# A window-attention block on eight cores: values of both images in one 128-row stationary block, score maxima by four 32-row tiles, first norm earlier in the feed-forward, input bias on ScalarE

### What is the reference?

```python
# x: (8, 64, 256, 256); windows of 8x8 tokens, 4 heads of 16 channels
xn = layernorm(x_hw, norm1_g, norm1_b)
qkv = windows(xn) @ qkv_w + qkv_b
attn = softmax(q @ k^T * hd**-0.5 + bias)          # 64 x 64 per window and head
x_hw = x_hw + merge(attn @ v) @ proj_w + proj_b
xn = layernorm(x_hw, norm2_g, norm2_b)
ffn = gelu(xn @ ffn_w1 + ffn_b1) @ ffn_w2 + ffn_w2_b
x_hw = x_hw + ffn + depthwise_conv3x3(x_hw) + dw_b
# layer 1
lf = tanh(batchnorm(mean(x) @ conv_w.T))            # per image: 8 groups x 9 taps
low = sum over 3x3 patches of x * lf
out = (low * (inside_all + 1) - inside_all * gap) * lamb_l + x * (lamb_h + 1)
```

### What does the change do?

- Values: the stationary block of a window and head now holds both images, on 128 rows and 64 columns, with zeros where rows of one image meet columns of the other. An octet takes 32 matmuls where it took 64.
- Maxima: the score banks are first filled with the bias alone, then four more matmuls, each on a 32-row tile, add the maxima. The maxima are brought by 8 small transfers in place of 4.
- First norm: for tile T+2 its rows, squares, statistics, root and turned rows all come earlier in the feed-forward of tile T; its spreads are issued in pairs around the first values of the next attention part, and VectorE applies them there.
- The four last guards move ahead of the feed-forward; q, k and v banks change; most convolution taps move behind the second norm's application (CUT 12 to 13).
- The input bias is added by ScalarE at the end of the feed-forward, not by GpSimd.

Setup code is left out of this diff.

```diff
--- before.py
+++ after.py
...
@@ -43,7 +43,7 @@
 HALF_TAPS = 2 * len(TAPS)
 
 HALF_BANK = BANK // 2
-CUT = 12
+CUT = 13
 MAX_UNIT = 64.0
 ACC_LAST_ROW, ACC_SEAM = TILES, TILES + 1
 COLS = 10
@@ -72,9 +72,13 @@
     last, count = [None] * 8, {"squared": 0, "ln_read": 0}
     for n, event in enumerate(order):
         by = "squared" if event[0].startswith("mean") else "ln_read"
-        late = event[0] == "scale1" and event[1] > 0
-        ahead = event[0] == "mean1" and event[1] > 1
-        place = 1 if late else 4 + event[2] % 2 if ahead else event[2] % 2 + (6 if by == "squared" and event[2] < 2 else 0)
+        first, k = event[0] == "mean1", event[2]
+        if by == "ln_read":
+            place = k % 2
+        elif first:
+            place = 4 + k % 2 if event[1] > 1 else (6, 7, 0, 1)[k]
+        else:
+            place = (2, 3, 6, 7)[k]
         number[event], bank[event] = n, place
...
                   for i in range(ORING)]
-        band = v[:].rearrange("p w j e -> p (w j e)")[:, 0:G * 3 * 64].rearrange("p (g j m) -> p g j m", g=G, j=3)
+        band = v[:].rearrange("p w j s e -> p (w j s e)")[:, 0:G * 3 * 64].rearrange("p (g j m) -> p g j m", g=G, j=3)
 
         spread_sh, spread_c, spread_l = z2[0:64, 0:128], z2[0:64, 128:192], z2[0:G * K2, 192:192 + G * K2]
...
         m_bank = s_bank
-        qk_banks = (s_bank, s_bank, o_bank, s_bank)
-        v_banks = (stat_bank, stat_bank, proj_bank, proj_bank)
+        qk_banks = (s_bank, o_bank, s_bank, o_bank)
+        v_banks = (stat_bank, stat_bank, stat_bank, proj_bank)
         f_banks = (3, 6, 7, 2)
         y_dram = nc.dram_tensor("y_scratch", [128, HROWS, IMG], F32, kind="Internal").ap()
 
 
-        names = """const_loaded strip_loaded bias_loaded bias_mm bias_pick prep_mm prep_ev dve_chain dve_prep bn_root bn_var flush_chain pool_prep ready
...
@@ -288,18 +296,19 @@
                 else:
                     sp.dma_start(edge_above[lower, :], x1_of(t)[upper, WS + 1, :]).then_inc(S["seam_x"], 16)
 
-            def max_rows(g):
+            def bring_max(g):
 
 
                 sp.wait_ge(S["max_copied"], g + 1)
-                for s in range(2):
-                    for cross in range(2):
-                        p0, c0 = 64 * (s ^ cross) + 32 * cross, 4096 * cross
-                        sp.dma_start(bias_max[64 * s + 63:64 * s + 64, c0:c0 + 4096].rearrange("p (a t) -> p a t", t=128),
-                                     mx_t[p0:p0 + 32, :]).then_inc(S["max_in"], 16)
+                for b in range(4):
+                    cross, hp = b // 2, b % 2
+                    for s in range(2):
+                        p0 = 64 * (s ^ cross) + 32 * cross + 16 * hp
+                        sp.dma_start(max_rows[32 * b + s:32 * b + s + 1, :].rearrange("p (a t) -> p a t", t=128),
+                                     mx_t[p0:p0 + 16, :]).then_inc(S["max_in"], 16)
 
             load_x(1)
-            max_rows(0)
+            bring_max(0)
             for t in range(TILES):
                 if t in (0, LAST):
...
@@ -407,17 +416,9 @@
                 pool.wait_ge(S["pool_step"], n + 5)
                 tt(rstd3[:, :, 4:6], whole, zero, add).then_inc(S["rstd_ready"], 1)
 
-            def residual_input(t):
-                pool.wait_ge(S["ln_read"], NORM_READ["scale1", t, NCH - 1])
-                nc.gpsimd.tensor_tensor(x_ring[t % 2], x_ring[t % 2], b_p[:, 0:1].broadcast_to([128, TOK]),
-                                        ALU.add).then_inc(S["xb_ready"], 1)
-
             root(0)
-            residual_input(0)
             root(1)
             for t in range(TILES):
-                if t < LAST:
-                    residual_input(t + 1)
                 power(second_norm(t), "pow_ready")
                 if t + 2 < TILES:
...
@@ -505,10 +503,14 @@
             def project_qk(g, k):
 
 
-                pe.wait_ge(S["ln_read"], NORM_READ["scale1", g, NCH - 1 if g else max(k, 1)])
-                if k in (1, 3):
-                    pe.wait_ge(S["q_ready"], 8 * g + 2 * (1 if k == 1 else 2))
-                    pe.wait_ge(S["k_ready"], 4 * g + (1 if k == 1 else 2))
+                pe.wait_ge(S["ln_read"], NORM_READ["scale1", g, NCH - 1])
+                if g and k >= 2:
+                    pe.wait_ge(S["squared"], NORM_READ["mean2", g - 1, 2 * k - 3])
+                elif g and k:
+                    pe.wait_ge(S["o_step"], 3 * OCTS * g - 2)
+                elif k >= 2:
+                    pe.wait_ge(S["q_ready"], 2 * k - 2)
+                    pe.wait_ge(S["k_ready"], k - 1)
                 for part in range(2):
                     for cross in range(2):
                         for s, h in halves():
@@ -520,8 +522,10 @@
                 last.then_inc(S["qk_mm"], 1)
 
             def project_v(g, k):
-                if k % 2:
+                if k:
                     pe.wait_ge(S["v_ready"], 4 * g + k)
+                if g and k == 3:
+                    pe.wait_ge(S["var_ready"], second_norm(g - 1))
                 for w8 in range(8):
                     for s, h in halves():
                         last = mm(ps[h, v_banks[k], 64 * w8:64 * w8 + 64], z1[h, 8 * k + w8, :], w_v[h, :],
@@ -559,17 +563,21 @@
 
 
                 if o == 0:
-                    pe.wait_ge(S["max_in"], 4 * 16 * (T + 1))
+                    pe.wait_ge(S["max_in"], 8 * 16 * (T + 1))
                     if T:
                         pe.wait_ge(S["gelu_done"], 16 * T)
-                for cross in range(2):
-                    for hp in range(2):
-                        b = 2 * cross + hp
-                        if o:
-                            pe.wait_ge(S["exp_done"], 16 * T + 4 * (o - 1) + b + 1)
-                        c0 = 4096 * cross + 1024 * o + BANK * hp
-                        mm(ps[:, s_bank + b, :], twice[:], bias_max[:, c0:c0 + BANK], start=True, stop=False,
-                           skip_group_check=True)
+                        if T < LAST:
+                            pe.wait_ge(S["var_ready"], first_norm(T + 1))
+                for b in range(4):
+                    if o:
+                        pe.wait_ge(S["exp_done"], 16 * T + 4 * (o - 1) + b + 1)
+                    mm(ps[:, s_bank + b, :], twice[:], bias_s[:, 2 * (b % 2):2 * (b % 2) + 2, :].rearrange(
+                        "p h n -> p (h n)").unsqueeze(1).broadcast_to([128, 4, 128]), start=True, stop=False,
+                       skip_group_check=True)
+                for b in range(4):
+                    mm(ps[:, s_bank + b, :], pick_max[32 * b:32 * b + 32, :],
+                       max_rows[32 * b:32 * b + 32, BANK * o:BANK * o + BANK], start=False, stop=False,
+                       skip_group_check=True)
                 for w4 in range(4):
                     for cross in range(2):
                         w = 8 * o + 4 * cross + w4
@@ -593,14 +601,13 @@
                         pe.wait_ge(S["o_step"], 3 * (OCTS * T + o - 1) + 1)
                     elif T == 0:
                         pe.wait_ge(S["squared"], NORM_READ["mean1", 1, 1])
-                    elif more:
-                        pe.wait_ge(S["var_ready"], first_norm(T + 1))
                     for w8 in range(8):
-                        for j in range(NH):
-                            weights = prob[:, o % 2, 2 * (w8 // 4) + j % 2, :].rearrange("p (w h n) -> p w h n", w=4, h=2)
-                            for s, h in halves():
-                                last = mm(ps[32 * j:32 * j + 32, o_bank + s, 64 * w8:64 * w8 + 64],
-                                          v[h, 8 * o + w8, j, :], weights[h, w8 % 4, j // 2, :], start=True, stop=True)
+                        for hp in range(2):
+                            weights = prob[:, o % 2, 2 * (w8 // 4) + hp, :].rearrange("p (w h n) -> p w h n", w=4, h=2)
+                            for h2 in range(2):
+                                last = mm(ps[64 * h2:64 * h2 + 64, o_bank + hp, 64 * w8:64 * w8 + 64],
+                                          v[:, 8 * o + w8, 2 * h2 + hp, :, :].rearrange("p s e -> p (s e)"),
+                                          weights[:, w8 % 4, h2, :], start=True, stop=True)
                     last.then_inc(S["pv_mm"], 1)
 
                 def project(o):
@@ -609,8 +616,8 @@
                     pe.wait_ge(S["o_ready"], OCTS * T + o + 1)
                     if o:
                         pe.wait_ge(S["x1_ready"], 4 * T + o)
-                    elif T == 0:
-                        pe.wait_ge(S["squared"], NORM_READ["mean1", 1, 2])
+                    elif more:
+                        pe.wait_ge(S["ln_read"], NORM_READ["scale1", T + 1, 2])
                     else:
                         pe.wait_ge(S["f_ready"], 4 * T - 1)
                     mm(ps[:, proj_bank, :], w_p, o_sb[:, o % 2, :], start=True, stop=True).then_inc(S["proj_mm"], 1)
@@ -626,31 +633,33 @@
                     norm_centre("mean1", 1, 0, lambda k: x_chunk(1, k))
```

(207 more changed lines are left out.)

56 lines of the change are left out of this document (23 added, 33 removed).

### What does the profiler show before the change?

How to read it: one execution, slowest core, us unless ns; L and a number is a source line. 1 busy time by engine, 2 the same in 40 slices (tenths; PEclk the granted TensorE clock), 3 DMA queues, 4 the chain that set the end, 5 groups by cost and what they waited for, 6 DMA issues and landing times.

```text
span 1494.2 us, 45914 instructions; the slowest of 8 cores (1481.4 to 1494.2 us)
## 1 busy us (share of the span) xinstructions
PE 1116.9 (75%) x20718; PEld 542.6 (36%) x20796; DVE 1034.3 (69%) x1451; ACT 718.1 (48%) x1138; POOL 273.4 (18%) x151
## 2 busy tenths in 40 slices
PE   1466978696868788786888796878787878764973
PEld 0234343434333333334343434343434334412321
DVE  3234778777877676777778676878777777776843
ACT  0232636363636455454455453646363645444655
POOL 0212121313122222222212021131312122010000
PEclk9977989899999989899889798989898888966997
DMA  2000000000000000001010100000000000076996
GB/s 78 1 3 12 23 3 30 28 30 31 31 31 30 31 29 30 31 3 59 3 59 2 59 2 31 31 31 30 31 30 31 30 31 2 32 167 146 250 266 162
DMA packets 46646, 72.54 MB, mean 49 GB/s; under 512 B 7788, under 2 KB 42228, under 8 KB 42484
## 3 DMA queue, kind: packets, MB, share of 16 engines
q1 hardware_dynamic: 42764, 52.67, 13.1%
q10 hardware_dynamic: 3688, 16.93, 2.9%
HBM read 34.84 MB, written 33.62 MB: 46 GB/s over the span
## 4 chain that ended last, share of the span: by engine, by line
PE 50%; DVE 18%; issue 10%; POOL 7%; SPq 6%; ACT 4%; DMA 2%; ACTq 1%; another core or an unknown queue 1%; DVEq 0%; POOLq 0%
PE ps L668 8%; PE ps L681 7%; POOL rstd L392 7%; PE ps L579 6%; PE ps L602 5%; PE ps L571 5%; PE ps L516 4%; PE ps L478 4%; SPq L353 4%; DVE z L1199 3%; PE ps L542 3%; PE ps L616 2%; DVE mx L1081 2%; DVE f L1100 2%; DVE z L1151 2%
## 5 line engine op out<-in xcount | busy, mean ns | idle before, releaser
L392 POOL TENSOR_TENSOR rstd<-var,half_neg 128x32 f32<-128x32 f32 x32 | 188.6, 5892 | 650.0 <-DVE var L1061 650.0
L871 ACT ACTIVATE rows_in<-ps 128x512 f32<-128x512 f32 x256 | 132.2, 603 | 209.0 <-PE ps L579 209.0
L919 ACT ACTIVATE rows_in<-ps,hidden 128x512 f32<-128x512 f32 x256 | 156.6, 687 | 131.8 <-PE ps L668 131.4
L817 ACT ACTIVATE rows_in<-ps,vecs,qmask 128x512 f32<-128x512 f32 x128 | 99.6, 778 | 210.8 <-PE ps L516 210.8
L1081 DVE TENSOR_REDUCE mx<-ps 128x8 bf16<-128x512 f32 x256 | 164.5, 684 | 47.3 <-PE ps L548 46.8
L1100 DVE SCALAR_TENSOR_TENSOR rows_in<-rows_in,channels 128x1024 f32<-128x1024 f32 x128 | 184.4, 1441 | 3.9
L1100 DVE SCALAR_TENSOR_TENSOR f<-x,channels,f 128x1024 f32<-128x1024 f32 x128 | 183.5, 1441 | 3.3
L1199 DVE STREAM_TRANSPOSE z<-ps 128x1024 f32<-128x1024 f32 x64 | 79.9, 1248 | 127.5 <-PE ps L602 126.4
L668 PE MATMUL ps<-z,w 64*128 64x512 f32 x512 | 153.8, 727 | 6.9 <-DVE z L1151 6.9
L602 PE MATMUL ps<-rows_in,v 64*32 64x64 f32 x8192 | 110.6, 239 | 55.3 <-issue 49.7
L571 PE MATMUL ps<-bias_max,twice 128*128 128x512 f16 x256 | 80.1, 443 | 76.7 <-issue 56.0
(11 more groups left out here) (196 smaller groups left out, 1401.5 us busy)
## 6 DMA issues: line engine op xcount, KB each, us to landing
rows_out<-in_x SPq DMA_DIRECT2D x16, 1024.0 KB, 5.7
out<-rows_out SPq DMA_DIRECT2D x56, 192.0 KB
rows_in<-y_scratch SPq DMA_DIRECT2D x10, 1024.0 KB, 9.6
y_scratch<-f ACTq DMA_DIRECT2D x8, 1024.0 KB, 5.0
y_scratch<-rows_in ACTq DMA_DIRECT2D x7, 1024.0 KB, 5.1
rows_in<-y_scratch SPq DMA_DIRECT2D x3, 896.0 KB, 15.8
rows_in<-y_scratch SPq DMA_DIRECT2D x3, 768.0 KB, 16.9
out<-rows_out SPq DMA_DIRECT2D x28, 60.0 KB
```

What stands on the lines that cost most here:

```text
L392: return tt(rstd[:], var[:], half_neg[:], ALU.pow).then_inc(S[signal], 1)
L871: actf(prob[:, o % 2, b, :], ps[:, s_bank + b, :], ACT.Exp).then_inc(S["exp_done"], 1)
L919: actf(hid[:, k % 2, j, :], ps[:, f_banks[j], :], ACT.Gelu, bias=b_1[:, j // 2:j // 2 + 1]).then_inc(S["gelu_done"], 1)
```

### How fast was the old version?

| what | value |
|---|---|
| time, median of 3 runs | 1540.51 us (1493.21 to 1581.56) |
| time of the profiled execution | 1496.04 us, span 1494.2 us |
| spans of the 8 cores | 1481.4 to 1494.2 us |
| mean granted TensorE clock of the cores | 0.874 to 0.888 |
| PE busy | 1116.9 us, 75% |
| DVE busy | 1034.3 us, 69% |
| ACT busy | 718.1 us, 48% |
| POOL busy | 273.4 us, 18% |
| chain that ended last, by engine | PE 50%, DVE 18%, issue 10%, POOL 7%, SP queue 6%, ACT 4% |
| L556, once in a tile (16 times) | first at 92.1 us, last at 1268.0 us |
| granted clock, 573.0 to 581.5 us | 1.00 |
| granted clock, 581.5 to 585.5 us | 0.72 |
| granted clock, 585.5 to 597.7 us | 0.81 |
| granted clock, 630.0 to 638.0 us | 0.72 |

### Did it help?

The kernel now needs 6.3% less time.

The changed kernel took 1399.86 us (median, 1398.57 to 1492.1) against 1516.88 us before (median, 1493.21 to 1581.56). In some runs the cores of one die, or of both, show a lower granted clock and take some per cent longer, and every ratio in this document leaves these runs out. The ratio is 0.9372, 95% interval 0.9345 to 0.9399: 6.3% less. The profiled execution has a span of 1397.5 us; the page of before gave 1494.2.

The account below looks back on a forecast made before the run. TensorE's order was taken to bound the 16 tiles at 78.4 us each; gains of 11.5 us less costs of 3.6 and 1.2 made 6.7 us a tile, 107 us off 1494, about 1390, taken as 1395; no range, adverse case 1534 us.

Parts of the forecast that it names:

- the hole ahead of the first scores with its clock loss: Attention part, before L571: the earlier first norm should remove most of the 4.37 us wait and about 2.5 us clock loss, 5 us.
- the one ahead of the q projection: Attention part, before the next q projection: of the 3.46 us wait for the norm's last application, 3 us should go.
- half of the idle time inside the values: Values in the attention part: halving the value instructions should remove about half of 55.3 us idle, 2 us a tile.
- the values to lose 0.9 us an octet: Values: the half-zero wider block needs about 1.7 to 2.1 us an octet, costing 0.9 us more, 3.6 us a tile.
- the four row-tile maxima to overlap: Score banks: the extra maxima, if their four row tiles overlap, cost 0.3 us an octet, 1.2 us a tile.
- 1.5 us a tile back around the second norm: Before the feed-forward: moved guards fill the second root's wait; the low-clock first up-projection of 3.78 us gives 1.5 us back.
- The sum of 6.7 us a tile: Whole tile: gains of 11.5 us less the costs of values and maxima; times 16 gives 107 us.
- The strongest way to the other side: Maxima not overlapping cost 6 us a tile, VectorE's later taps delay the feed-forward 3 us: 1534 us; no chance given.
- ScalarE's input bias was forecast to hide: End of the feed-forward: ScalarE's added pass of some 2 us a tile mostly hides while TensorE begins the scores.

### Why was the prediction right in its total and wrong in three of its terms?

The main cause of the 6.3%: TensorE stood still in the attention part of every tile, and the change closes two kinds of holes there, which had to go together. One kind are the waits for the first norm (76.7 us ahead of the first score matmuls and 49.3 us ahead of the q projection in the whole run, 6.6 and 0.8 us after); the new order of the work closes them, and alone gives 1446.4 us, ratio 0.9691. The other kind are holes inside the values, 55.3 us in the whole run, where the small value matmuls used up TensorE's instructions faster than new ones came; the two-image blocks halve the number of these matmuls and leave 8.3 us. With value blocks and row-tile maxima alone in the old order the kernel took 1498.7 us, ratio 1.0018, no difference. Both together give 0.9372, double what the parts give when added. In the old order the time saved inside the values was waited out again at the first norm (a wait of 4.65 us stood behind them, and from its end to the q projection it was 21.2 us with the new blocks and 21.3 with the old); in the new order TensorE paces the attention part, idle for 1.3 of 23.6 us, and the value blocks are worth 59 us.

Three runs show what those holes hang on. With the 32-column blocks kept but each matmul covering two windows, so 32 matmuls an octet instead of 64, the values and their idle time fell from 173.0 to 82.9 us, and the ratio from 0.9766 to 0.9106, 99 us. With the 64-column blocks kept but each matmul split in two, 64 again, there are next to no holes, but the values took 3.95 us an octet instead of 2.08, as their weight loads fill the time, and the kernel 1516.4 us. With 256 records a tile left out ahead of the values, the holes of the fourth octets came after the same record as with them, in all 15 tiles that have one.

The traces say why. TensorE's instructions come by packets of 16384 bytes on the queue that the page calls "instruction", one for 256 of its records. In the new order with the old value blocks all 40 stops inside the values lie at one place of such a block (ahead of record 187 or 188 modulo 256), and each ends 1.3 to 1.5 us after a packet has landed. An octet of the old values has 128 load and 128 matmul records and passes in 1.48 us, while the packets of that run never started less than 3.3 us apart. An octet of the new values has half as many records in 2.08 us, so that a block lasts some 4 us, an estimate from these numbers; the split ones use a block in 3.95 us; neither is faster than the packets.

Point by point:

- The prediction took 5 us a tile for the hole ahead of the first scores with its clock loss and 3 us for the one ahead of the q projection. Right in kind and somewhat low: in the tile read the 4.37 and the 3.46 us are gone, in the whole run 4.4 and 3.0 us of idle time a tile, and the attention part runs at granted clock 1.00 for 0.86. But it put the first hole down to GpSimd's root first. In the tile read the root was ready at 582.2 us, 2.1 us before VectorE turned it into rows, because VectorE normalised the first values before. What ended that wait last was VectorE's order. VectorE, and the root's last step on GpSimd, in the kernel before:

```profile
581.27 1.25 DVE L1199 STREAM_TRANSPOSE z<-ps 128x1024 f32<-128x1024 f32 x1 [1.66 <-PE ps L602]
...
584.30 0.67 DVE L1067 STREAM_TRANSPOSE rstd_rows<-rstd 128x512 bf16<-128x512 bf16 x1
```

```profile
581.98 0.25 POOL L408 TENSOR_TENSOR rstd<-rstd,zero 128x32 bf16<-128x32 f32 x1
```

- It took half of the idle time inside the values, 2 us a tile, as the return of fewer instructions. Too small: 47.0 of 55.3 us went, 2.9 us a tile.
- It expected the values to lose 0.9 us an octet, since half of the 64-column block is zeros. The new length was right (forecast 1.7 to 2.1 us, measured 2.08), the loss was not: an octet of the old values at full clock without a hole took 1.48 us (in the run with the order alone), not half of 1.77, so the loss is 0.6 us. The page's totals say less still, 110.6 us of busy values before and 133.5 after, 0.36 us an octet, as part of the old ones ran at the lower clock.
- It expected the four row-tile maxima to overlap and to cost 0.3 us an octet. They do overlap: four took 0.40 us where one has a mean of 388 ns. In time, the kernel with row-tile maxima and the old values was 11 us slower than with the old maxima and the old values, 0.7 us a tile for 1.2 forecast; ScalarE's copy of v in two pieces is in these 11 us too.
- It expected 1.5 us a tile back around the second norm, with guards (the matmuls from which the next tile's score maxima are taken) filling the wait for the second root. This step failed, in sign: the stage from the second norm's centring to the first up-projection grew from 15.6 to 21.0 us. The moved guards wait for VectorE's maximum of an earlier one, so they do not only fill the wait, they outlast it: the root was turned into rows at 579.8 us, and the first up-projection began at 585.6 us, 5.8 us later where it had been 1.5, and at the low clock as before (3.78 us, granted 0.50). Another 1.0 us is the root itself, 6.42 us for 5.45. With the moved guards put back behind the up-projections, the stage took 17.75 us, and the kernel 1391.1 us, 8 us less. Most of the 3.2 us was given back in the feed-forward, 30.25 us for 27.5.
- The sum of 6.7 us a tile met 6.24 measured. In the tile read the attention part is 12.8 us shorter, where the terms had made 5.2, and the second norm's stage 5.4 us longer, where 1.5 were to be won; this makes 7.4 for the forecast 6.7. The attention part gave more because its holes inside the values were 3.9 us in that tile, the new values cost less than 3.6 us, and the lower clock had stretched more of the work than the 5 us held. The total is right by errors that cancel, which is luck.
- The strongest way to the other side, maxima that do not overlap and taps that hold back the feed-forward, did not come: the feed-forward is 27.5 us in both.
- ScalarE's input bias was forecast to hide. It does, and so did GpSimd's: with the bias back on GpSimd the kernel took 1402.7 us, ratio 0.9379 for 0.9372. The convolution tap that had met GpSimd's pass, 4.23 us for 1.28, was off the path.

Transfers of data are not needed for a hole inside the values: before the change one of 1.62 us fell where the DMA engines were fully busy (410 GB/s), and two of 1.32 and 0.91 us where they moved nothing. The instruction queue moved 165 packets with 2.70 MB before, 16.4 KB each, and 135 after. The Trainium skill, "Runtime: NRT & Kernel Launch", section "Instruction fetch mechanics", says that instructions come in blocks of 16 KiB and that crossing a block is mostly hidden. The size agrees with the 16384 bytes. The crossing is not hidden in the old values, where it cost up to some 3 us, and there the measurement decides. What stays open is why a packet does not start sooner: no run changed the blocks' places alone.

### What carries over to other kernels?

Where a run of small matmuls has idle stretches that the profile calls "issue", count TensorE's records between them and look at the packets of the instruction queue: here 256 records in 1.48 us were faster than the packets, and 256 in 3.95 us were not. Cover more columns or rows with each matmul, even with zeros in the block, and check what paces them then. A gain on an engine counts only where nothing behind it waits longer; test parts alone and together, for here one part gave 3%, the other nothing, and both 6%. Leave out a number of records that is no multiple of the distance between the holes, or the test cannot move them. Work moved into a wait must be shorter than the wait along its own chain, here matmul, maximum, next matmul, and not only on the engine that waits.

### What was not expected of the hardware?

- Values of 64 columns of weights take the time of their loads: 128 records with half the columns moved took 3.95 us, with loads busy for 3.83 of them, and 64 records took 2.08 us, 31 and 32.5 ns a record. The Trainium skill, "TensorE: Matmul & The Clock Gate", section "LDWEIGHTS (loading the stationary operand)", puts a load at its columns over 1.2 in ns, which would be 53 ns, an estimate by that page. The trace does not agree with it for these loads, and the measurement decides.
- The low clock can follow a hole: behind a hole of 2.45 us the projection took 2.07 us for 1.12, and the q projection 1.60 for 1.09; the granted clock was 1.00 from 585.2 to 590.6 us and 0.61 from 590.6 to 595.0. It does not always: behind a hole of 2.34 us, 5.5 us earlier, the clock stayed at 1.00 and the projection took 1.12 us.
- Short GpSimd operations of the root's splitting took 1.26 to 1.31 us beside convolution taps on VectorE (607.1 to 611.1 us), where without taps they took 0.25 us. The timelines of GpSimd, first of the kernel before, then of the kernel after:

```profile
580.99 0.25 POOL L402 TENSOR_TENSOR rstd<-rstd 128x32 f32<-128x32 f32 x1
```

```profile
607.22 1.26 POOL L411 TENSOR_TENSOR rstd<-rstd 128x32 f32<-128x32 f32 x1
```
